# DLRM tower: the top layers in pairs of blocks, with a smaller scratch for the gathers

### Which function is being tuned?

```python
e = jnp.stack([tbl_f[ids[:, f]] for f in range(32)], axis=1)      # 2048 x 32 x 16, f32
xk = x0 = e
for W in (W0, W1, W2):                                            # 64 outputs each
    xk = relu(einsum('bmd,bhd,mhk->bkd', x0, xk, W))
    outs.append(sum(xk, axis=2))
h = concatenate(outs + [dense_ctx], axis=1)                       # 2048 x 208
h = relu(h @ W_top1 + b_top1)                                     # 512
h = relu(h @ W_top2 + b_top2)                                     # 256
y = h @ W_top3                                                    # 1
```

### What does the change do?

The blocks 0 to 13 go through h1, h2 and y as seven pairs, 256 columns at a time; the blocks 14 and 15 stay single. With 256 columns only half of the output tiles of h1 or h2 fit in the shared PSUM bank, so each of the two is done in two parts (part 0 and 1). A table WORK now names the unit into which each piece is slipped; pair k gets its h1 parts at (1, t+1, 0) and (2, t, 0), its h2 parts at (1, t+3, 0) and (2, t+2, 0) and its y at (2, t+2, 1), with t = 4k + 5; the last pair's five pieces stand in five consecutive units from (1, 30, 0) on. The folds stay per block, at the units where they were. Buffers of the top layers hold two blocks, the dense features come 256 columns at a time, the outputs leave in nine transfers, and the scratch in which gathers' descriptors are kept has 4096 bytes a partition, not 8192.

```diff
+PAIRS = BLOCKS // 2
+TOPS = [(2 * q, 2) for q in range(PAIRS - 1)] + [(BLOCKS - 2, 1), (BLOCKS - 1, 1)]
...
+def small_work():
+
+    work = {(2, 2 * c, 1): ("fold01", c, 0) for c in range(BLOCKS)}
+    work.update({(2, 2 * c + 2, 0): ("fold2", c, 0) for c in range(BLOCKS - 1)})
+    for k in range(PAIRS - 1):
+        t = 4 * k + 5
+        places = [(1, t + 1, 0), (2, t, 0), (1, t + 3, 0), (2, t + 2, 0), (2, t + 2, 1)]
+        if k == PAIRS - 2:
+            places = [(1, t + 1, 0), (1, t + 1, 1), (2, t, 0), (2, t, 1), (1, t + 2, 0)]
+        work.update(zip(places, [("h1", k, 0), ("h1", k, 1), ("h2", k, 0), ("h2", k, 1), ("y", k, 0)]))
+    work[2, STEPS - 1, 0], work[2, STEPS - 1, 1] = ("h1", PAIRS - 1, 0), ("h2", PAIRS - 1, 0)
+    return work
+
+
+WORK = small_work()
+
+
 def top_order():
 
-    order = []
-    for c in range(BLOCKS + 1):
-        if c > 0:
-            order.append(("fold2", c - 1))
-        if c < BLOCKS:
-            order.append(("fold01", c))
-        if c > 0:
-            order += [("h1", c - 1), ("h2", c - 1), ("y", c - 1)]
-    return order
+    last = [("y", PAIRS - 1, 0), ("fold2", BLOCKS - 1, 0), ("h1", PAIRS, 0), ("h2", PAIRS, 0), ("y", PAIRS, 0)]
+    return [WORK[key] for key in UNITS if key in WORK] + last
...
-        top_z = [sb("top_z_even", [P, 2, BLOCK]), sb("top_z_odd", [P, 2, BLOCK])]
-        top_h1 = sb("top_h1", [P, TOP1 // P, BLOCK])
-        top_h2 = sb("top_h2", [P, TOP2 // P, BLOCK])
-        top_y = sb("top_y", [1, BLOCK])
+
+        top_z01 = sb("top_z01", [P, 2, 2 * BLOCK])
+        top_z2d = sb("top_z2d", [REST + DIM, 2 * BLOCK])
+        top_h1 = sb("top_h1", [P, TOP1 // P, 2 * BLOCK])
+        top_h2 = sb("top_h2", [P, TOP2 // P, 2 * BLOCK])
+
+        top_y = w0_mirror[0:1, :, :].rearrange("p t n -> p (t n)")
 
         acc = [pb(f"acc{n}", [P, BANK]) for n in range(3)]
         x_ps = [pb("x_ps0", [P, STEP]), pb("x_ps1", [P, STEP])]
-        top_ps = pb("top_ps", [P, TOP1 // P, BLOCK])
+        top_ps = pb("top_ps", [P, BANK])
...
+        def top_parts(k, tiles):
+
+            return [range(tiles)] if TOPS[k][1] == 1 else [range(n, n + tiles // 2) for n in range(0, tiles, tiles // 2)]
+
+        def top_columns(k, place):
+
+            width = TOPS[k][1] * BLOCK
+            return slice(place * width, (place + 1) * width)
...
-                if t % 2 == 1 and t + 1 < STEPS:
-                    c = (t + 1) // 2
-                    if c >= 2:
-                        sp.wait_ge(top_written, TURN["h1", c - 2] + 1)
-                    load_dense(c)
-            sp.wait_ge(out_written, 16 * BLOCKS)
+                if t % 4 == 2 and t > 2:
+                    load_dense(t // 4)
+            sp.wait_ge(out_written, 16 * len(TOPS))
...
-            def h1_out(c):
-                act.wait_ge(top_written, TURN["h1", c] + 1)
-                for t in range(TOP1 // P):
-                    ins = nc.scalar.activation(top_h1[:, t, :], top_ps[:, t, :], ACT.Relu, bias=bt1[:, t:t + 1])
...
+            def h1_out(k, part):
+                act.wait_ge(top_written, TURN["h1", k, part] + 1)
+                for n, t in enumerate(top_parts(k, TOP1 // P)[part]):
+                    ins = nc.scalar.activation(top_h1[:, t, columns(*TOPS[k])], top_ps[:, top_columns(k, n)], ACT.Relu,
+                                               bias=bt1[:, t:t + 1])
                 ins.then_inc(top_read, 1)
 
...
+                if n > 0 and UNITS[n - 1] in WORK:
+                    kind, which, part = WORK[UNITS[n - 1]]
+                    if kind == "fold01":
+                        fold01_out(which)
+                    if kind == "fold2":
+                        fold2_out(which)
...
-            def top_h1_mm(c):
-                pe.wait_ge(dense_in[c % 2], 16 * loads(c))
-                pe.wait_ge(top_read, TURN["h1", c])
-                for t in range(TOP1 // P):
-                    nc.tensor.matmul(top_ps[:, t, :], wt1[:, 0, t * P:(t + 1) * P], top_z[c % 2][:, 0, :],
-                                     start=True, stop=False)
-                    ins = nc.tensor.matmul(top_ps[:, t, :], wt1[0:REST + DIM, 1, t * P:(t + 1) * P],
-                                           top_z[c % 2][0:REST + DIM, 1, :], start=False, stop=True)
+            def top_h1_mm(k, part):
+                first, blocks = TOPS[k]
+                pe.wait_ge(dense_in, 16 * (first // 2 + 1))
+                pe.wait_ge(top_read, TURN["h1", k, part])
+                for n, t in enumerate(top_parts(k, TOP1 // P)[part]):
+                    nc.tensor.matmul(top_ps[:, top_columns(k, n)], wt1[:, 0, t * P:(t + 1) * P],
+                                     top_z01[:, first // 2 % 2, columns(first, blocks)], start=True, stop=False)
+                    ins = nc.tensor.matmul(top_ps[:, top_columns(k, n)], wt1[0:REST + DIM, 1, t * P:(t + 1) * P],
+                                           top_z2d[:, columns(first, blocks)], start=False, stop=True)
                 ins.then_inc(top_written, 1)
 
-            def top_h2_mm(c):
-                pe.wait_ge(top_read, TURN["h2", c])
-                for u in range(TOP2 // P):
+            def top_h2_mm(k, part):
+                pe.wait_ge(top_read, TURN["h2", k, part])
+                for n, u in enumerate(top_parts(k, TOP2 // P)[part]):
                     for t in range(TOP1 // P):
-                        ins = nc.tensor.matmul(top_ps[:, u, :], wt2[:, t, u * P:(u + 1) * P], top_h1[:, t, :],
+                        ins = nc.tensor.matmul(top_ps[:, top_columns(k, n)], wt2[:, t, u * P:(u + 1) * P],
+                                               top_h1[:, t, columns(*TOPS[k])],
                                                start=(t == 0), stop=(t == TOP1 // P - 1))
                 ins.then_inc(top_written, 1)
 
-            def top_y_mm(c):
-                pe.wait_ge(top_read, TURN["y", c])
+            def top_y_mm(k):
...
-                if (layer, g) == (1, 1) and s >= 4 and s % 2 == 0:
-                    top_h1_mm((s - 4) // 2)
-                if (layer, g) == (2, 0):
-                    if s % 2 == 0 and s >= 2:
-                        top_fold2(s // 2 - 1)
-                    elif s == STEPS - 1:
-                        top_h1_mm(BLOCKS - 2)
-                    elif s % 2 == 1 and s >= 3:
-                        top_h2_mm((s - 3) // 2)
-                if (layer, g) == (2, 1) and s % 2 == 0:
-                    if s == 0:
-                        pe.wait_ge(fold_ready, 3)
-                    top_fold01(s // 2)
-                if (layer, g) == (2, 1) and s % 2 == 1 and s >= 3:
-                    if s == STEPS - 1:
-                        top_h2_mm(BLOCKS - 2)
-                    else:
-                        top_y_mm((s - 3) // 2)
+                if (layer, s, g) == (2, 0, 1):
+                    pe.wait_ge(fold_ready, 3)
+                if (layer, s, g) in WORK:
+                    kind, which, part = WORK[layer, s, g]
+                    if kind == "fold01":
+                        top_fold01(which)
+                    if kind == "fold2":
+                        top_fold2(which)
+                    if kind == "h1":
+                        top_h1_mm(which, part)
+                    if kind == "h2":
+                        top_h2_mm(which, part)
+                    if kind == "y":
+                        top_y_mm(which)
                 vec_tiles(layer, s, g, ops - 1)
-            top_y_mm(BLOCKS - 2)
+            top_y_mm(PAIRS - 1)
             top_fold2(BLOCKS - 1)
-            top_h1_mm(BLOCKS - 1)
-            top_h2_mm(BLOCKS - 1)
-            top_y_mm(BLOCKS - 1)
+            top_h1_mm(PAIRS, 0)
+            top_h2_mm(PAIRS, 0)
+            top_y_mm(PAIRS)
...
-    nc = bacc.Bacc("TRN2", target_bir_lowering=False, num_devices=1, dynamic_dma_scratch_size=8192)
+    nc = bacc.Bacc("TRN2", target_bir_lowering=False, num_devices=1, dynamic_dma_scratch_size=4096)
```

More of the change, by code:

```diff
@@ L215, in build @@
         summed = [sem(f"x{n + 1}_summed") for n in range(3)]
-        dense_in = [sem("dense_even_in"), sem("dense_odd_in")]
+        dense_in = sem("dense_in")
         top_written, top_read = sem("top_written"), sem("top_read")
@@ L220, in build, with columns @@
         block = ctx.enter_context(nc.Block())
-        def loads(c):
-            return c // 2 + 1
+        def columns(first, blocks):
+            return slice(first % 2 * BLOCK, (first % 2 + blocks) * BLOCK)
+        def top_parts(k, tiles):
[3 more added lines that the diff above has]
+            return slice(place * width, (place + 1) * width)
         def rows_written(s):
@@ L231, in _, with load_dense @@
         def _(sp):
-            def load_dense(c):
-                sp.dma_start(top_z[c % 2][REST:REST + DIM, 1, :], dense_t[:, c * BLOCK:(c + 1) * BLOCK]
-                             ).then_inc(dense_in[c % 2], 16)
+            def load_dense(q):
+                if q > 0:
+                    sp.wait_ge(top_written, TURN["h1", q - 1, 1] + 1)
```

(75 more changed lines are left out.)

### Where does the old version spend its time?

The page is one execution under the profiler, slowest core; times in us unless marked ns, Lnnn a source line. Parts: engine busy times, 40 slices in busy tenths (PEclk is TensorE's granted clock), DMA queues, the critical chain, the costliest instruction groups (busy, mean ns, idle before and its releaser), DMA issues.

```text
span 1198.6 us, 16279 instructions
## 1 busy us (share of the span) xinstructions
PE 1133.8 (95%) x6344; PEld 536.0 (45%) x6344; DVE 1090.1 (91%) x551; ACT 271.8 (23%) x465; POOL 975.6 (81%) x691
## 2 busy tenths in 40 slices
PE   0389999999999999999999999999999999999998
PEld 0123336364553636455363645435354443535444
DVE  0489999999999999999999999999999999999992
ACT  0112122222222222222222222222222222222211
POOL 6778788888888888888888888888888888885450
PEclk9899999999999999999999999999999999999999
DMA  3887565677656567765666775566676656676130
GB/s 101 243 287 244 185 201 200 221 239 230 202 162 196 204 216 240 227 194 172 191 210 215 241 227 185 177 191 213 217 241 210 186 163 202 215 234 237 37 71 1
DMA packets 108077, 234.55 MB, mean 196 GB/s; under 512 B 20224, under 2 KB 37904, under 8 KB 108000
## 3 DMA queue, kind: packets, MB, share of 16 engines
q1 hardware_dynamic: 54720, 162.14, 37.5%
q10 hardware_dynamic: 36896, 67.13, 20.3%
q0 software_dynamic: 16384, 4.23, 3.5%
HBM read 157.92 MB, written 8.40 MB: 139 GB/s over the span
## 4 chain that ended last, share of the span: by engine, by line
PE 74%; POOL 11%; DVE 7%; issue 6%; DMA 1%; SPq 0%; ACT 0%; DVEq 0%; POOLq 0%; ACTq 0%
PE acc L541 65%; POOL emb L302 7%; DVE zv L375 6%; POOL zp L316 4%; PE top_ps L623 2%; PE top_ps L613 1%; PE acc L565 1%; PE top_ps L615 1%; PE top_ps L605 1%; DMA rot<-x_rows 1%; PE top_ps L630 1%; PE top_ps L592 1%; DMA x_rows<-x0t 0%; POOL x_sum L327 0%; SPq L240 0%
## 5 line engine op out<-in xcount | busy, mean ns | idle before, releaser
L375 DVE TENSOR_TENSOR zv<-x_ps,rot 128x2048 f32<-128x2048 f32 (+1 forms) x516 | 1073.1, 2146 | 60.8 <-PE acc L541 38.5
L541 PE MATMUL acc<-zv,w_sb 128*64 128x512 f32 x3356 | 774.5, 596 | 18.4 <-DVE zv L375 14.9
L302 POOL DMA_INDIRECT emb<-tables,idx x512 | 487.5, 952 | 142.8 <-issue 133.4
L541 PEld LDWEIGHTS acc<-zv,w_sb 128*64 128x64 f32 x3356 | 300.1, 137 | 394.9 <-issue 278.4
L316 POOL TENSOR_TENSOR zp<-rot,x_rep 128x1024 f32<-128x1024 f32 x125 | 429.1, 3433 | 33.5 <-PE acc L541 19.3
L425 ACT ACTIVATE x_ps<-x_rep 128x1024 f32<-128x1024 f32 x128 | 132.0, 1031 | 369.5 <-DVE zv L375 236.0
L541 PE MATMUL acc<-zp,w_sb 128*64 128x512 f32 x740 | 185.8, 593 | 1.4 <-POOL zp L316 1.0
L452 ACT ACTIVATE x_sb<-acc 128x256 f32<-128x256 f32 (+1 forms) x128 | 59.3, 489 | 343.0 <-PE acc L541 342.6
L541 PE MATMUL acc<-zv,w 128*64 128x256 f32 x1024 | 119.8, 387 | 13.4 <-DVE zv L375 13.4
L541 PEld LDWEIGHTS acc<-zp,w_sb 128*64 128x64 f32 x740 | 63.6, 137 | 98.5 <-issue 73.9
L541 PEld LDWEIGHTS acc<-zv,w 128*64 128x64 f32 x1024 | 71.3, 138 | 60.1 <-DVE zv L375 18.7
(11 more groups left out here) (30 smaller groups left out, 162.8 us busy)
## 6 DMA issues: line engine op xcount, KB each, us to landing
rot<-x_rows SPq DMA_DIRECT2D x256, 512.0 KB, 7.7
x_rep<-x_sb ACTq DMA_DIRECT2D x256, 256.0 KB
quad<-x_rows SPq DMA_DIRECT2D x32, 512.0 KB
emb<-tables,idx POOLq DMA_INDIRECT x512
x_rows<-x0t SPq DMA_DIRECT2D x128, 64.0 KB
w_sb<-w SPq DMA_DIRECT2D x2, 512.0 KB
wt<-w_top SPq DMA_DIRECT2D x1, 512.0 KB
wt<-w_top SPq DMA_DIRECT2D x1, 256.0 KB
```

Source lines behind the costliest of these rows:

```text
L302: nc.gpsimd.indirect_dma_start(emb[s % EMBS][:, i, :], None, tables, bass.IndirectOffsetOnAxis(ap=idx[:, s, i:i + 1], axis=0)).then_inc(ga ...
L375: nc.vector.tensor_tensor(out=zv[:, n % RING, 0:tiles, :], in0=bass.AP(x_ps[unit % 2], 0, [[STEP, P], [0, tiles], [1, STEP]]), in1=rot[s % ...
L541: ins = nc.tensor.matmul(acc[bank][HID * ab:HID * ab + HID, 0:width], weights, z[:, ab * BANK + n * width:ab * BANK + (n + 1) * width], st ...
```

### What were the times without the change?

| | |
|---|---|
| median of three runs | 1199.86 us (1199.17 to 1200.56) |
| the profiled execution's own time | 1200.42 us |
| its span in the profile | 1198.6 us |
| TensorE (PE) busy | 1133.8 us, 95% |
| VectorE (DVE) busy | 1090.1 us, 91% |
| GpSimd (POOL) busy | 975.6 us, 81% |
| ScalarE (ACT) busy | 271.8 us, 23% |
| mean of one gather on POOL, of 512 | 952 ns |
| chain that ended last | PE 74%, POOL 11%, DVE 7%, issue 6% |

### What happened to the run time?

The kernel needs nearly the same time, 0.37% more.

The changed kernel takes 1204.01 us (median of ten runs, 1202.62 to 1206.48), the kernel before in the same sessions 1199.79 us. The ratio is 1.0037, with a 95% interval of 1.0029 to 1.0045: 4.4 us slower (the plain medians differ by 4.2 us). The prediction was 1202.5 us, that is 2.6 us slower, and 4.3 us at the top of its range: the direction was right, the size 1.8 us too small.

What follows compares the result with a forecast made beforehand. The prediction took the end as GpSimd's last hold of TensorE, near 1041 us, plus TensorE's work behind it: 11.62 - 8.99 = +2.6 us on the median of 1199.86 us gave 1202.5 us, between 1200.2 and 1204.2.

Steps and rivals of the forecast that it cites:

- GpSimd's queue sets the pace late in the run, and the top layers don't touch it.: Chain after about 668 us: repeats every 70.73 us, GpSimd's queue untouched; TensorE's savings before 1041 us only bring waiting.
- What TensorE saves in a pair is small.: h1, h2 and y on TensorE: 8.72 us a pair against 8.99 before, 0.27 us saved in each of seven pairs.
- The last hold lies in the second half of layer 1 of step 28, at 1041 us, and only what stands behind it counts.: End of run: work behind GpSimd's last product, just before 1041.31 us, grows by 11.62 - 8.99 = +2.6 us.
- The smaller scratch counts for nothing.: Gathers' scratch: counted at nothing; gathers waiting for space in half of it would add to the slower side.
- The way to a faster kernel: GpSimd's queue faster, or TensorE not held at step 28: 1198.0 us; faster by over 0.2% had chance 0.06.

### Why the prediction got the direction right and the size too small

The main cause of the loss: making pairs delays the top layers' products, and 4.4 us more of them than before end up behind the last moment at which GpSimd still holds TensorE, near 1034 us, from where only TensorE's remaining work counts. With single blocks in their old units and everything else as changed the kernel took 1200.44 us (ratio 0.9997); with single blocks, but those of blocks 11 to 13 moved later, so that h1, h2 and y of three blocks and not of two stand behind that moment, it took 1205.21 us (1.0043), as slow as the change (1.0037).

- **GpSimd's queue sets the pace late in the run, and the top layers don't touch it.** This was right. GpSimd began the two-tile product of step 28's first half at 1029.37 us before and at 1029.35 us after. With one of sixteen gathers a step left out, GpSimd stopped holding TensorE, and the loss vanished: 1197.23 us without the change, 1195.71 us with it.
- **What TensorE saves in a pair is small.** Right: the estimates were 1.94 us for a half of h1 or h2 and 0.96 us for a pair's y; the chain shows 1.92 and 0.95. That is 4 x 1.92 + 0.95 = 8.63 us a pair instead of 8.98 for two blocks. With a shorter queue on GpSimd two blocks took TensorE 139.55 us in pairs and 140.02 us singly, a saving of 0.47 us. TensorE's busy time fell by 2.5 us in all, and none of it reached the end.
- **The last hold lies in the second half of layer 1 of step 28, at 1041 us, and only what stands behind it counts.** This step failed. It took the place of the hold from where the chain of the kernel before leaves GpSimd for the last time. But that kernel was held one unit earlier too, by 0.40 us, at GpSimd's two-tile product that ends at 1034 us, and at 1041 us by only 0.37 us more. In the changed kernel the block of time that ends at this product has two halves of h1 in it (3.8 us) where h1, h2 and y of one block stood (4.5 us), and a half of h2 stands right behind the product. So TensorE waits 1.57 us at 1034 us and not at all at 1041 us, and that half of h2, 1.92 us, belongs to the end as well. The sum with it: h2 of the pair of blocks 10 and 11 and its y, 2 x 1.92 + 0.95 = 4.79 us, and the last pair 8.63 us, less the 8.98 us that stood there before, is 4.44 us, where the prediction had 2.6. Two smaller terms that the prediction lacked too nearly cancel: the hold of 0.37 us at 1041 us is gone, and there are eight pieces behind 1034 us instead of six, at some 0.15 us each beyond their own records (an estimate from the lines of the last section). From TensorE's first record on that product to the end of the run it was 164.6 us before and 168.9 us after. Moving that one half of h2 ahead of the unit gave 1202.35 us (ratio 1.0025), and the stretch from that product's end to the end of the run fell from 169.0 to 167.5 us.
- **The smaller scratch counts for nothing.** Right, as far as was tried: with single blocks in their old units, but the smaller scratch and the new buffers and transfers, the ratio was 0.9997, and the mean of a gather is 953 ns after the change, 952 before. No run changed the scratch alone.
- **The way to a faster kernel** that the prediction named was TensorE not being held, so that the savings, 1.9 us by its estimate, count in full. That needs a shorter queue on GpSimd: only with one of sixteen gathers left out did the change not lose (1195.71 against 1197.23 us, a gain of 1.5 us that the intervals don't make certain).

By busy time TensorE (95%) was far ahead of GpSimd (81%), but in the kernel before GpSimd set the pace for some 360 us. The Trainium skill, page "Perfetto Trace Analysis", section "Identifying the Most-Contended Engine", takes the engine of highest occupancy as the one to optimize first, with a warning that TensorE's busy share is a poor measure of how close that engine is to its limit. Here GpSimd's share misled too: it leaves out the 0.30 us from one gather to the next, and before gathers GpSimd was idle for 142.8 us in all. Even with these it comes to 93%, below TensorE: an average over the span doesn't show which engine holds the other in a part of it. The next section of that page, "Optimization Strategy", says that some kernels have several regimes with different most-contended engines; this trace agrees, with a period of 139.69 us for two blocks in one and 141.51 us in the other, in the changed kernel.

### What carries over to other kernels?

Where an engine that the change doesn't touch holds the busiest engine up to some moment, that moment is the start of the bill: list what the change moves across it, and not what it saves in all. Batching work over more of the loop delays it, and a delayed piece costs its full time if it crosses the last hold. Find that hold anew for the changed order: at each earlier meeting point, compare the time from start to start with that of the same stretch where nothing waits. Here 4.54 against 4.14 us showed a hold one unit before the place where the chain of waits left GpSimd.

### What did the runs show of the hardware that was not expected?

The product records of 256 columns cost TensorE hardly less per column than those of 128: eight of 256 take 1.92 us, sixteen of 128 take 1.98 us.

A piece that is slipped in costs a little more than its own records. In the changed kernel the records on two successive products of GpSimd start 6.87 us apart with nothing slipped in (709.23 to 716.10 us), and 8.94 us apart with a half of h2 of 1.93 us between them (1135.37 to 1144.31 us): 2.07 us, 0.14 us more than the piece.

```profile
709.23 1.03 PE L574 MATMUL acc<-zp,w_sb 128*64 128x512 f32 x4
...
716.10 1.89 PE L574 MATMUL acc<-zp,w_sb 128*64 128x512 f32 x8
...
1135.37 1.03 PE L574 MATMUL acc<-zp,w_sb 128*64 128x512 f32 x4
...
1144.31 1.89 PE L574 MATMUL acc<-zp,w_sb 128*64 128x512 f32 x8
```

Half of the descriptor scratch made no difference to 512 gathers, though four come in a row at 1.25 us from start to start; this page row of the changed kernel (line, operation, count, busy us, mean ns, idle time before) has the same 0.95 us each:

```profile
L326 POOL DMA_INDIRECT emb<-tables,idx x512 | 488.2, 953 | 142.7 <-issue 137.0
```
